# The router's rank: one sum over equal and greater flags laid side by side

**Profile.** One profiled execution on the slowest core, in us unless ns is written; L12 is line 12 of the kernel. 1 busy time (PEld: TensorE's weight loads), 2 busy tenths in 40 slices (PEclk: granted clock), 3 DMA queues, 4 the chain that ended last, 5 costly groups with the idle time before them and its releaser, 6 DMA issues.

```text
span 890.4 us, 17991 instructions
## 1 busy us (share of the span) xinstructions
PE 875.3 (98%) x6374; PEld 846.3 (95%) x6374; DVE 700.2 (79%) x1729; ACT 324.5 (36%) x727; POOL 536.1 (60%) x576
## 2 busy tenths in 40 slices
PE   8799999999999999999999999999999999999998
PEld 5689899999999999999999999999999999999998
DVE  5878577887887878878778778788787787887875
ACT  4668533333333233332333332333323323333332
POOL 7447454666666656656566566666665666666644
PEclk9999999999999999999999999999999999999999
DMA  8910000222222221221221212212212122122212
GB/s 297 352 42 1 25 30 21 46 86 75 51 85 58 63 86 39 84 78 48 84 71 55 84 42 81 81 43 83 73 54 84 42 84 77 49 83 70 57 66 78
DMA packets 33421, 66.96 MB, mean 75 GB/s; under 512 B 4722, under 2 KB 23796, under 8 KB 32948
## 3 DMA queue, kind: packets, MB, share of 16 engines
q1 hardware_dynamic: 23300, 39.77, 12.0%
q0 software_dynamic: 9312, 25.44, 10.7%
q10 hardware_dynamic: 720, 0.59, 0.4%
HBM read 31.96 MB, written 33.82 MB: 74 GB/s over the span
## 4 chain that ended last, share of the span: by engine, by line
PE 91%; DVE 2%; issue 0%; ACT 0%; DVEq 0%
PE psum L698 28%; PE psum L699 27%; PE psum L700 27%; PE psum L818 3%; PE psum L685 2%; PE psum L730 2%; PE psum L740 1%; PE psum L742 1%; DVE region L1355 1%; PE psum L801 0%; DVE region L1379 0%; PE psum L822 0%; DVE region L1395 0%; DVE region L1352 0%; DVE region L1357 0%
## 5 line engine op out<-in xcount | busy, mean ns | idle before, releaser
L1557 POOL TENSOR_TENSOR hid_lo<-region,hid_hi 128x384 fp32r<-128x384 f32 (+1 forms) x220 | 223.3, 1015 | 239.7 <-ACT hid_hi L1059 238.9
L698 PE MATMUL psum<-xT_hi,wgu_hi 128*128 128x384 f32 (+1 forms) x880 | 294.7, 335 | 0.0
L699 PE MATMUL psum<-xT_lo,wgu_hi 128*128 128x384 f32 (+1 forms) x880 | 294.3, 334 | 0.0
L700 PE MATMUL psum<-xT_hi,wgu_lo 128*128 128x384 f32 (+1 forms) x880 | 294.2, 334 | 0.0
L1059 ACT ACTIVATE hid_hi<-region 128x384 fp32r<-128x384 f32 (+1 forms) x220 | 115.1, 523 | 406.8 <-DVE region L1379 406.8
L698 PE MATMUL psum<-wdn_hi,hid_hi 128*128 128x256 f32 x660 | 192.4, 291 | 1.6 <-DVE region L1395 1.2
L700 PE MATMUL psum<-wdn_hi,hid_lo 128*128 128x256 f32 x660 | 185.8, 282 | 0.0
L699 PE MATMUL psum<-wdn_lo,hid_hi 128*128 128x256 f32 x660 | 185.7, 281 | 0.0
L698 PEld LDWEIGHTS psum<-xT_hi,wgu_hi 128*128 128x128 f32 x880 | 165.7, 188 | 0.3 <-ACT ctxT L1017 0.3
L699 PEld LDWEIGHTS psum<-xT_lo,wgu_hi 128*128 128x128 f32 x880 | 165.7, 188 | 0.0
L700 PEld LDWEIGHTS psum<-xT_hi,wgu_lo 128*128 128x128 f32 x880 | 165.2, 188 | 0.0
(11 more groups left out here) (192 smaller groups left out, 1022.9 us busy)
## 6 DMA issues: line engine op xcount, KB each, us to landing
out<-region SPq DMA_DIRECT2D x20, 768.0 KB, 3.3
compact_rows<-keep SPq DMA_DIRECT2D x1, 8448.0 KB, 25.3
compact_rows<-region SPq DMA_DIRECT2D x21, 256.0 KB, 2.1
ctxT<-in_w_ffn SPq DMA_DIRECT2D x3, 1280.0 KB, 10.9
compact_rows<-region SPq DMA_DIRECT2D x21, 128.0 KB, 1.7
region<-compact_rows,out_idx POOLq DMA_INDIRECT x125, 3.3
region<-biased_rows,table_idx POOLq DMA_INDIRECT x66, 2.8
region<-in_w_qk SPq DMA_DIRECT2D x2, 512.0 KB, 7.9
```

The lines of the kernel that those rows point to most:

```text
L698: mm(o, lhs[0], rhs[0], start=start, stop=False)
L699: mm(o, lhs[0], rhs[1], start=False, stop=False)
L700: return mm(o, lhs[1], rhs[0], start=False, stop=stop)
L1557: G.tensor_tensor(hid_lo[:, slot, 0:n], hid[:, j % 2, 0:n], hid_hi[:, slot, 0:n].bitcast(F32), ALU.subtract).then_inc(hlo_done, 1)
```

**Old kernel.**

- time, median of 3 runs: 893.44 us (893.08 to 893.49)
- profiled execution, its own time: 892.23 us
- its span: 890.4 us
- granted TensorE clock, mean: 1.0 of full speed
- TensorE matmul busy: 875.3 us (98%)
- TensorE weight load busy: 846.3 us (95%)
- VectorE busy: 700.2 us (79%)
- ScalarE busy: 324.5 us (36%)
- GpSimd busy: 536.1 us (60%)

**Computes.**

```python
scores = jax.nn.softmax(x @ router_w, axis=-1)
topk_w, topk_idx = jax.lax.top_k(scores, TOP_K)          # TOP_K = 6 of E = 8
g = jnp.einsum('td,edf->etf', x, w_gate)
u = jnp.einsum('td,edf->etf', x, w_up)
f_all = jnp.einsum('etf,efd->ted', jax.nn.silu(g) * u, w_down)
picked = jnp.take_along_axis(f_all, topk_idx[:, :, None], axis=1)
y = jnp.sum(picked * topk_w[:, :, None], axis=1).reshape(B, S, D)
y = y + _glu_mlp(hidden_states, ws_gate, ws_up, ws_down)
```

**Change tried.** The two flag arrays, equal and greater, were stored one after the other; now for each tile and expert i the 8 equal flags and the 8 greater flags stand side by side in one row of 16. The pass that added both arrays together is gone, and the reduce runs over 16 flags where it ran over 8. The greater comparison moves up to stand right behind the equal comparison, ahead of the multiply with the triangle (j < i). The counts of the ordering semaphore shift by one.

```diff
-        cmp = part(region, 5520, 2, CT * E * E)
+        cmp = part(region, 5520, CT, E, 2 * E)
...
-            G = [cmp[:, i, :].rearrange("p (t i j) -> p t i j", i=E, j=E) for i in range(2)]
-            R = 10
+            G = [cmp[:, :, :, i * E:(i + 1) * E] for i in range(2)]
+            R = 9
...
                 V.tensor_tensor(G[0], other, mine, ALU.is_equal).then_inc(r_order, 1)
+                V.tensor_tensor(G[1], other, mine, ALU.is_gt)
                 after(dve, r_order, R * c + 2)
 
-                V.tensor_tensor(G[0], G[0], tri.unsqueeze(1).to_broadcast([P, CT, E, E]), ALU.mult)
-                V.tensor_tensor(G[1], other, mine, ALU.is_gt).then_inc(r_order, 1)
+                V.tensor_tensor(G[0], G[0], tri.unsqueeze(1).to_broadcast([P, CT, E, E]), ALU.mult).then_inc(r_order, 1)
                 after(dve, r_order, R * c + 3)
-                V.tensor_tensor(G[0], G[0], G[1], ALU.add).then_inc(r_order, 1)
-                after(dve, r_order, R * c + 4)
-                V.tensor_reduce(L[4], G[0], axis=AX.X, op=ALU.add).then_inc(r_order, 1)
+                V.tensor_reduce(L[4], cmp, axis=AX.X, op=ALU.add).then_inc(r_order, 1)
```

More of the change, by code:

```diff
@@ L1349, in softmax_out @@
                 V.tensor_tensor(G[0], other, mine, ALU.is_equal).then_inc(r_order, 1)
+                V.tensor_tensor(G[1], other, mine, ALU.is_gt)
                 after(dve, r_order, R * c + 2)
-                V.tensor_tensor(G[0], G[0], tri.unsqueeze(1).to_broadcast([P, CT, E, E]), ALU.mult)
-                V.tensor_tensor(G[1], other, mine, ALU.is_gt).then_inc(r_order, 1)
+                V.tensor_tensor(G[0], G[0], tri.unsqueeze(1).to_broadcast([P, CT, E, E]), ALU.mult).then_inc(r_order, 1)
                 after(dve, r_order, R * c + 3)
-                V.tensor_tensor(G[0], G[0], G[1], ALU.add).then_inc(r_order, 1)
-                after(dve, r_order, R * c + 4)
-                V.tensor_reduce(L[4], G[0], axis=AX.X, op=ALU.add).then_inc(r_order, 1)
+                V.tensor_reduce(L[4], cmp, axis=AX.X, op=ALU.add).then_inc(r_order, 1)
                 after(dve, tanh_done, c + 1)
                 V.tensor_scalar(L[5], L[3], -1.0, 1.0, ALU.mult, ALU.add).then_inc(r_order, 1)
+                after(dve, r_order, R * c + 5)
+                V.reciprocal(L[5], L[5]).then_inc(r_order, 1)
                 after(dve, r_order, R * c + 6)
-                V.reciprocal(L[5], L[5]).then_inc(r_order, 1)
+                V.scalar_tensor_tensor(L[3], L[3], 1.0, L[5], ALU.add, ALU.mult).then_inc(r_order, 1)
                 after(dve, r_order, R * c + 7)
-                V.scalar_tensor_tensor(L[3], L[3], 1.0, L[5], ALU.add, ALU.mult).then_inc(r_order, 1)
+                V.tensor_reduce(lsum, L[3], axis=AX.X, op=ALU.add).then_inc(r_order, 1)
                 after(dve, r_order, R * c + 8)
-                V.tensor_reduce(lsum, L[3], axis=AX.X, op=ALU.add).then_inc(r_order, 1)
-                after(dve, r_order, R * c + 9)
                 V.reciprocal(lrec, lsum)
                 V.scalar_tensor_tensor(L[5], L[4], TOP - 0.5, L[3], ALU.is_lt, ALU.mult).then_inc(r_order, 1)
-                after(dve, r_order, R * c + 10)
+                after(dve, r_order, R * c + 9)
                 V.tensor_tensor(weight[:, par], L[5], lrec.unsqueeze(2).to_broadcast([P, CT, E]), ALU.mult).then_inc(weight_done, 1)
```

**Forecast.** TensorE was taken to bound the kernel; VectorE's chain would shorten by 1.25 us per chunk, more than the largest halt of 0.63, so 6.4 of 7.5 us of halts would be gained: 887.0 us, range 885.3 to 889.5.

**Outcome.** Run time went down by 0.76%.

After the change the kernel takes 886.68 us (median of 6 runs, 885.3 to 888.47); the kernel before took 893.47 us beside it (6 runs). The ratio is 0.9924, with a 95% interval of 0.9912 to 0.9936: 6.8 us less, or 5.7 to 7.9 us by the interval.

The account below looks back on a forecast made before the run.

Parts of the forecast that it names:

- Which work sets the time: TensorE sets the pace; its 21 waits before down projections, 7.5 us in all, for VectorE's L1395 would go whole.
- How much a removed halt is worth: TensorE's 7.5 us of idle weight load at down projections would give 6.4 us, between 5.0 and 7.5.
- How much shorter the chain gets: VectorE's rank chain: add 1.42 and gap 0.03 gone, reduce 0.20 longer, so 1.25 us less per chunk.
- Why the add was dear: VectorE's flag add L1355, 1.42 us against 0.35, waits for GpSimd's subtract because both inputs are whole, unrepeated SBUF operands.
- Its other witness: VectorE's L1339, 24 elements with whole, unrepeated inputs like the flag add, takes 0.53 us where L1343 takes 0.18.
- The feared way to slower: Reduce and strided multiply meet GpSimd, each 1.07 us longer; chain grows 0.9 us in 21 chunks: 912 us; slower chance 0.04.

**Why the prediction was right, and where its reading was not.**

**Which work sets the time: right.** The prediction held that TensorE paces the kernel, that nearly its only halts in the chunks were 21 waits, 7.5 us in all, for an add queued on VectorE behind the router's rank chain (the instructions that compare, count and weight the logits), and that the change would remove them whole and nothing else. It forecast 887.0 us; measured were 886.68 against 893.47. Twenty of the waits, 7.0 us, were for that add; the other, 0.53 us, ended with a GpSimd subtract. The halts fell from 7.5 us to 0.2 us, and from the first weight load of the chunks to the end the span shrank by 6.9 us. That is the main cause of the measured outcome: VectorE reaches the down product's add about 0.65 us earlier in a typical chunk, so TensorE no longer stops for its bank. Three runs bear it out. With four useless comparisons added behind the chain of the changed kernel the halts returned (15.7 us of idle weight load) and the time rose to 901.1 us; with one it stayed at 886.45 us. With the change's layout and order alone, the add kept, the halts stayed at 7.4 us and the time at 893.14 us. It is not that one add alone that matters: with the flag add kept and only the down product's add moved ahead of the chain, its own halts went, but TensorE stopped for other results of VectorE behind the chain, and the kernel took 898.21 us.

**How much a removed halt is worth: right.** The prediction took 6.4 us for the 7.5 us of idle weight load, between 5.0 and 7.5. Measured were 6.8 us. A typical chunk, whose halt was 0.29 us of idle weight load, went from 35.32 to 35.06 us.

**How much shorter the chain gets: mis-sized.** The prediction summed that VectorE would need "1.42 + 0.03 - 0.20 = 1.25 us less per chunk": the flag add and one gap gone, the reduce longer. Measured were 0.65 us less on the timeline of a typical chunk, from the first comparison to the end of the one-minus (2.95 to 2.30 us), and 0.57 us less by the chain's busy time. Its parts were nearly right: the add's 1.42 us went, and the reduce grew from 0.353 to 0.553 us, the 0.20 forecast. What was missing is that the wait passed on. The one-minus, 24 elements, rose from 0.168 to 0.826 us: it now stands at VectorE's front while GpSimd's subtract runs, and ends 0.03 to 0.06 us behind it in all 22 chunks. A wait until another engine's instruction ends can't be saved by taking out the instruction that bore it; what is saved is the work that stood behind the wait and now runs ahead of it. Here that was mostly the 0.23 us that the add still took after the subtract's end, and the reduce. The time didn't suffer, since even 0.65 us is more than the typical halt needed (0.29 us of idle weight load), and 0.48 us was left as slack. Three halts were longer, 0.63, 0.64 and 0.74 us; the prediction named 0.63 as the largest. They went too, but not by the margin it counted on: in those chunks the chain got 1.50, 1.06 and 0.78 us shorter, because the subtract stood elsewhere against it, and in the last of them the add ends 0.16 us before the matmul, with no slack. That the halts went whole there was partly luck.

**Why the add was dear: half right.** The prediction read it as waiting for GpSimd, and that reading stood. But it laid it to both inputs being whole, unrepeated operands, and took the 0.35 us of the comparisons and the multiply as proof that repeated ones are free. That step was wrong. A comparison with repeated operands, put in the add's place, took 1.42 us. With the down product's add moved ahead of the chain, the multiply, which has a repeated operand, met the subtract and took 1.49 us, while the flag add took 0.36. The comparisons had been cheap because they stood ahead of the subtract, in most chunks while GpSimd was in an indirect DMA. In the trace before, all 22 flag adds ended 0.21 to 0.23 us after a subtract of GpSimd, whatever their length (0.92 to 1.83 us) and wherever they started (from 0.58 us ahead of it to 0.37 us behind its start). Its other witness, a sum of 24 elements that takes 0.53 us on average, was a wait too: in 20 chunks it ended 0.03 to 0.05 us behind another subtract of GpSimd, and in the other two it took 0.17 and 0.18 us. The Trainium skill, "SBUF — State Buffer", section "Who interferes with whom", says that a VectorE instruction with two SBUF inputs contends with a GpSimd instruction that reads SBUF, not with one that only writes it. The trace agrees for the subtract, whose two inputs lie in SBUF: a comparison in the add's place took 1.42 us. The comparisons beside the indirect DMA took 0.35 us; whether that one reads SBUF the trace doesn't show. No run here moved the subtract itself, so that it is the releaser rests on the ends that coincide and on the operations changing places.

**The feared way to slower.** It was that the reduce and the strided multiply would meet GpSimd as the add had, for 912 us. The reduce did overlap the subtract in all 22 chunks, for 0.24 us in a typical one and in four of them from its start to its end, and took 0.55 us in each. The same section of the Trainium skill holds that a reduce never contends on this chip, and the trace agrees. The multiply, at 0.350 us, still started ahead of the subtract; what it would have cost in the add's place no run shows for its new layout.

**What to carry to other kernels.**

Before costing a removed instruction at its recorded duration, see whether its end is pinned to another engine's instruction. If it is, the next instruction that competes will take up the wait, and the saving is only what can be moved from behind the wait to ahead of it.

An engine off the critical path matters up to the point where its result is late. Measure the slack there from the two timelines: 0.27 us more work per chunk was free, 1.08 us more cost 14.4 us in all. Be as careful when reordering as when adding: moving one 0.42 us add ahead put the rest of the queue 0.6 us later against another engine's instruction, and a kernel that should have lost its halts lost 5 us instead.

**What the runs showed of the hardware that was not expected.**

A one-input instruction waits too: the one-minus (`tensor_scalar`, 24 contiguous elements, SBUF to SBUF) took 0.17 us clear of GpSimd's subtract and up to 0.98 us beside it, always ending within 0.06 us after it. A little `tensor_scalar` with 3 elements in the normalising (L1260) shows the same: 0.36 us on average before, 0.19 us after, when it reached its place later against a subtract, and 0.70 us in most chunks with the down product's add moved ahead, when it reached it earlier. The same section of the Trainium skill counts `tensor_scalar` among the operations that can take the shared ports, and these rows agree.

The one that starts first in the record is not always served first. In one chunk of the kernel before the flag add starts at 399.92 us, 0.58 us ahead of the subtract's record, time enough for the 0.36 us that it took once it stood clear, and still ends 0.23 us behind the subtract, after 1.83 us. Yet in the last chunk the greater comparison starts 0.01 us ahead of the subtract's record and takes its ordinary 0.35 us. When GpSimd's hold began, the trace doesn't show; GpSimd's recorded starts are rough.
